# One fp32 product for the attention values in place of three fp16 ones, in a two-layer transformer kernel

## The chip, the cores and the metric

The kernel runs on one core of one Trainium2 chip. The metric is device time in microseconds (us). A core has five engines with instruction streams of their own: TensorE (PE in the profile; PEld are its weight loads), VectorE (DVE), ScalarE (ACT), GpSimd (POOL) and SyncE (SP). They meet only at semaphores.

## The reference, cut to what matters

`x` and `ctx` are (32, 128, 128) in fp32. Four blocks follow each other, each added to `x`:

```python
x = x + xattn0(layernorm(x), ctx)          # 16 heads of 8
x = x + ffn0(layernorm(x))                 # 32 experts, 4 chosen per token
x = x + xattn1(layernorm(x), ctx, mask)    # 16 heads of 64, masked
x = x + ffn1(layernorm(x))                 # 8 experts, 2 chosen, one shared
# both attentions, per batch and head:
scores = einsum('bhqd,bhkd->bhqk', Q, K) / sqrt(head_dim)
attn = softmax(scores)                     # second: times the key mask, renormalised
out = einsum('bhqk,bhkd->bhqd', attn, V)   # then @ Wo
```

## The kernel before, in words

The four blocks run one after the other: `attention0` (about 50 to 310 us), `experts0` with its routing (to about 736 us, overlapping the first preparations of the next), `attention1` (about 715 to 1230 us), `ffn` (to the end). Tokens lie on the 128 partitions.

Both attentions walk over 64 steps `s`: batch `b = s // 2` of 32, half `j = s % 2`, so 8 heads a step. Four batches form a group. In every step one batch half is at each of these stages, several steps apart, and the order in which each engine meets them is written out in one loop per engine (lines 239, 281, 382, 426 for the first, 639, 700, 792, 859 for the second):

- maxima: products of queries and keys (L168; L573), and a reduction on VectorE for the row maxima (L354; L767). They are transposed on TensorE and copied by ScalarE as fp16 (L303; L691).
- scores, transposed, with the negative maxima added inside the product (L152; L556 and L559).
- ScalarE reads the scores twice: once to fp32 `probs` (L296; L663), once to fp16 `p_hi` (L297; L664). GpSimd subtracts, `p_lo = probs - p_hi` in fp16 (L438; L862).
- values: per head three fp16 products add up in one fp32 PSUM bank, `p_hi*v_hi`, `p_hi*v_lo`, `p_lo*v_hi` (L194 to L196; L591 to L593). The probabilities are the stationary side (128 by 128), the values the moving one: 9 columns in the first attention, 65 in the second, the last being ones (or the mask), which gives the denominator. To keep `p_lo` out of fp16's smallest numbers, the exponent is lifted by ln 64 (`lifted`), which the division takes out again.
- VectorE divides (L360, L364; L775, L777, L783), TensorE transposes (L201; L629), ScalarE copies (L288; L697), TensorE projects (L205, L206; L635, in fp32), VectorE adds to `x` (L371; L740).

Between these stand the projections of the next group ("fills"): for each, TensorE computes, ScalarE copies the upper half out and VectorE subtracts for the lower one. For the values these are `v_hi` (L277; L685) and `v_lo` (L343; L755). The first attention has one PSUM bank for fills and spreads 5 kinds over 8 steps; the second has a ring of three banks whose order `work1` and `places1` fix; a bank is free when its last reader has counted in `s_free`.

What the steps around the values wait for: in the first attention `values(s - 3)` waits for `s_plo`, and in the first half of a batch for `s_x`, the residual add of the batch before, since values, transposes and projection share one bank. ScalarE's exponentials wait for `s_plo` of three steps before. In the second attention the values are cut into two parts of 4 heads, `values(s - 1, 0)` and `values(s - 1, 1)`, with other work between them; each waits for `s_att`, VectorE's division of the part before, since both use the one bank PV.

GpSimd also has a queue of its own in the second attention: it fetches the rows that the experts wrote (L849, an indirect DMA, four for each batch, two in each step up to the last group), and VectorE adds them to `x` (`combine`, L715) in every second step, ahead of its reduction of the maxima. In that queue the subtraction for `p_lo` stands first in each step:

```python
if 0 <= s < NP:
    pool.wait_ge(s_exp_hi, s + 1)
    nc.gpsimd.tensor_tensor(p_lo[:, s % 3, :], probs[:, s % 2, :], p_hi[:, s % 3, :],
                            ALU.subtract).then_inc(s_plo, 1)
g, at = divmod(s + 21, 8)
if 1 <= g < G:
    for k in (0, 1) if at % 2 == 0 else (2, 3):
        fetch(g * GB + at // 2, k)
```

`fetch(b, 0)` waits until the batch two before has been combined.

Of the kernel before, what the change touches and what calls it, by code (L numbers as in the profile page):

```python
# [3 lines left out]

# [14 lines left out]
P = 128  # L19
H = 16  # L20
# [7 lines left out]
LIFT = 64.0  # L28
LN_LIFT = math.log(LIFT)
# [6 lines left out]
NPR = 3  # L36
# [16 lines left out]
def attention0(nc, mem, psum, x_all, ctx_all, const, w, dram):  # L53
# [4 lines left out]
    lifted = LN_LIFT / scale  # L58
# [16 lines left out]
    v_hi, v_lo = sb("v_hi", [P, NB0, GB, H, D0 + 1], F16), sb("v_lo", [P, NB0, GB, H, D0 + 1], F16)  # L75
    negmax, negmax_t = sb("negmax", [P, 2, H]), sb("negmax_t", [H, 4, P], F16)
    probs = sb("probs", [P, NPR, 1024])
    p_hi, p_lo = sb("p_hi", [P, RING0, 1024], F16), sb("p_lo", [P, RING0, 1024], F16)
# [7 lines left out]
    s_fill, s_hi, s_lo = sem("fill"), sem("hi"), sem("lo")  # L86
# [4 lines left out]
    s_sc, s_exp_hi, s_plo, s_pv = sem("scores"), sem("exp_hi"), sem("p_lo"), sem("pv")  # L91
    s_rden, s_att, s_att_mm, s_att_t, s_out, s_x = (sem(n) for n in ("rden", "att", "att_mm", "att_t", "out", "x"))

    with nc.Block() as block:

        @block.sync
        def _(sp):
            def spill_queries(g):
                sp.wait_ge(s_lo, 5 * g + 3)
                if g >= 2:  # L100
                    sp.wait_ge(s_spread, SPREADS * 16 * (g - 1))
                sp.dma_start(narrow_q[g % 2], q_hl[:, :, :]).then_inc(s_spill_q, 16)

            def spill_keys(g):
                sp.wait_ge(s_lo, 5 * g + 4)
                sp.dma_start(narrow_k[g % 2], k_hl[:, :, :]).then_inc(s_spill_k, 16)
# [36 lines left out]
        def _(pe):  # L143
            def scores(s):
                b, j = divmod(s, 2)
                tok = slice(b % GB * P, (b % GB + 1) * P)
                par = b // GB % NB0
                pe.wait_ge(s_row[b % 4], 16 * (b // 4 + 1))
                if s >= 2:
                    pe.wait_ge(s_exp_hi, s - 1)  # L150
# [21 lines left out]
            def transpose_maxima(b, s):  # L172
                pe.wait_ge(s_max, 2 * b + 2)
                if b:
                    pe.wait_ge(s_nmt, b)
                if n := fills_before(s):
                    pe.wait_ge(s_lo, n)
                nc.tensor.transpose(F_BANK[0:H, 0:P], negmax[:, b % 2, :], ident[:]).then_inc(s_nmt_mm, 1)

            def values(s):  # L180
                b, j = divmod(s, 2)
                par = b // GB % NB0
                if s % 8 == 0:
                    pe.wait_ge(s_lo, 5 * (s // 8) + 5)
                pe.wait_ge(s_plo, s + 1)
                if j == 0 and b:
                    pe.wait_ge(s_x, b)
                for r in (2 * j, 2 * j + 1):
                    for i in range(4):
# [3 lines left out]
                        hi, lo = v_hi[:, par, b % GB, h, :], v_lo[:, par, b % GB, h, :]  # L193
# [14 lines left out]
            def fill(s):  # L208
                g, kind = fill_of(s)
                n = 5 * g + kind  # L210
                if n:
                    pe.wait_ge(s_lo, n)
# [46 lines left out]
        def _(act):  # L259
            def fill(s):  # L260
# [13 lines left out]
                else:  # L274
                    if g >= NB0:
                        act.wait_ge(s_pv, 8 * (g - NB0) + 8)
                    nc.scalar.activation(v_hi[:, g % NB0, :, :, 0:D0].rearrange("p j h d -> p (j h) d"),  # L277
                                         F_BANK.rearrange("p (h d) -> p h d", d=D0), ACT.Copy).then_inc(s_hi, 1)

            act.wait_ge(s_set, 1)  # L280
            for s in range(FIRST, LAST):
# [7 lines left out]
                if 0 <= s < NP:  # L289
                    act.wait_ge(s_sc, s + 1)  # L290
                    if s >= NPR:
                        act.wait_ge(s_plo, s - NPR + 1)
                    if s >= RING0:
                        act.wait_ge(s_pv, s - RING0 + 1)
                    pair = T_BANK[:, 2 * (s % 2):2 * (s % 2) + 2, :].rearrange("p a n -> p (a n)")
                    nc.scalar.activation(probs[:, s % NPR, :], pair, ACT.Exp, scale=scale)  # L296
                    nc.scalar.activation(p_hi[:, s % RING0, :], pair, ACT.Exp, scale=scale).then_inc(s_exp_hi, 1)  # L297
                if even and 0 <= s + LM0 - 2 < NP:
# [4 lines left out]
                    nc.scalar.activation(negmax_t[:, b % 4, :], F_BANK[0:H, 0:P], ACT.Copy, bias=lifted).then_inc(s_nmt, 1)  # L303
# [8 lines left out]
        def _(dve):  # L312
# [17 lines left out]
            def lower(s):  # L330
                g, kind = fill_of(s)
                n = 5 * g + kind
                dve.wait_ge(s_hi, n + 1)
# [8 lines left out]
                else:  # L342
                    last_ = nc.vector.tensor_tensor(  # L343
                        v_lo[:, g % NB0, :, :, 0:D0].rearrange("p j h d -> p (j h) d"),
                        F_BANK.rearrange("p (h d) -> p h d", d=D0),
                        v_hi[:, g % NB0, :, :, 0:D0].rearrange("p j h d -> p (j h) d"), ALU.subtract)
# [32 lines left out]
            nc.vector.memset(v_lo[:, :, :, :, D0], 0.0)  # L379
            nc.vector.memset(v_hi[:, :, :, :, D0], 1.0).then_inc(s_set, 1)  # L380
# [24 lines left out]
        def _(pool):  # L405
# [20 lines left out]
            for s in range(FIRST, LAST):  # L426
# [64 lines left out]
def attention1(nc, mem, psum, x_all, ctx_all, const, w, rows_y, chosen):  # L491
# [5 lines left out]
    lifted = LN_LIFT / scale  # L497
# [17 lines left out]
    v_hi, v_lo = sb("v_hi", [P, 2, GB, H, HD + 1], F16), sb("v_lo", [P, 2, GB, H, HD + 1], F16)  # L515
    negmax, negmax_t = sb("negmax", [P, 2, P]), sb("negmax_t", [P, 2, P], F16)
    probs = sb("probs", [P, 2, 1024])
    p_hi, p_lo = sb("p_hi", [P, 3, 1024], F16), sb("p_lo", [P, 3, 1024], F16)
# [9 lines left out]
    s_mm, s_max, s_sc, s_exp_hi, s_plo, s_pv = (sem(n) for n in ("max_mm", "max", "scores", "exp_hi", "p_lo", "pv"))  # L528
# [6 lines left out]
    with nc.Block() as block:  # L535

        @block.tensor
        def _(pe):
# [4 lines left out]
            def scores(s):  # L543
# [3 lines left out]
                if s:  # L547
                    pe.wait_ge(s_exp_hi, s)
# [28 lines left out]
            def values(s, part):  # L577
                b, j = divmod(s, 2)
                par = b // GB % 2
                if part == 0:  # L580
                    pe.wait_ge(s_plo, s + 1)
# [5 lines left out]
                for i in range(4):  # L587
                    h = 2 * (4 * j + i) + part
                    o, q = PV[:, i * (HD + 1):(i + 1) * (HD + 1)], lane(part, i)
                    hi, lo = v_hi[:, par, b % GB, h, :], v_lo[:, par, b % GB, h, :]  # L590
# [64 lines left out]
        def _(act):  # L655
            def exponentials(s):
                act.wait_ge(s_sc, s + 1)
                if s >= 2:
                    act.wait_ge(s_plo, s - 1)
# [3 lines left out]
                nc.scalar.activation(probs[:, s % 2, :], pair, ACT.Exp, scale=scale)  # L663
                nc.scalar.activation(p_hi[:, s % 3, :], pair, ACT.Exp, scale=scale).then_inc(s_exp_hi, 1)  # L664

            def shared(item):
# [13 lines left out]
                elif kind == "v":  # L680
                    if n[0] >= 2:
# [3 lines left out]
                    nc.scalar.activation(v_hi[:, n[0] % 2, t, half * 8:half * 8 + 8, 0:HD],  # L685
                                         o.rearrange("p (h d) -> p h d", d=HD), ACT.Copy,
                                         scale=mask[:, b:b + 1]).then_inc(s_upper[bank], 1)
                elif kind == "nmt":
                    if n >= 2:
                        act.wait_ge(s_sc, 2 * (n - 2) + 2)  # L690
                    nc.scalar.activation(negmax_t[:, n % 2, :], o[:, 0:P], ACT.Copy, bias=lifted).then_inc(s_free[bank], 1)  # L691
# [16 lines left out]
        def _(dve):  # L708
# [22 lines left out]
            def shared(item):  # L731
# [3 lines left out]
                if kind in ("nmt", "att"):  # L735
# [5 lines left out]
                else:  # L741
                    uppers = sum(1 for i, (bk, c) in place.items()
                                 if bk == bank and c <= count and i[0] in ("x", "c", "q", "k", "v"))
# [7 lines left out]
                elif kind == "v":  # L751
                    t, half = divmod(n[1], 2)
                    b = n[0] * GB + t
                    heads = slice(half * 8, half * 8 + 8)
                    last_ = nc.vector.scalar_tensor_tensor(  # L755
                        v_lo[:, n[0] % 2, t, heads, 0:HD], o.rearrange("p (h d) -> p h d", d=HD), mask[:, b:b + 1],
                        v_hi[:, n[0] % 2, t, heads, 0:HD], ALU.mult, ALU.subtract)
# [28 lines left out]
            nc.vector.memset(negmax[:, :, :], 0.0)  # L786
            nc.vector.memset(v_lo[:, :, :, :, HD], 0.0).then_inc(s_set, 1)
# [23 lines left out]
        def _(pool):  # L811
# [28 lines left out]
            def column(g):  # L840
                if g >= 2:
                    pool.wait_ge(s_pv, 2 * (8 * (g - 2) + 8))
                nc.gpsimd.tensor_copy(v_hi[:, g % 2, :, :, HD],
# [15 lines left out]
            for s in range(FIRST, LAST):  # L859
                if 0 <= s < NP:  # L860
                    pool.wait_ge(s_exp_hi, s + 1)
                    nc.gpsimd.tensor_tensor(p_lo[:, s % 3, :], probs[:, s % 2, :], p_hi[:, s % 3, :],  # L862
                                            ALU.subtract).then_inc(s_plo, 1)
# [1113 lines left out]
```

## Time and profile before

| | |
|---|---|
| time, median of 3 runs | 1423.77 us (1422.42 to 1429.88) |
| the profiled execution | 1421.58 us, its span 1419.8 us |
| TensorE busy | 914.3 us, 64% |
| TensorE weight loads busy | 693.6 us, 49% |
| VectorE busy | 797.4 us, 56% |
| ScalarE busy | 621.0 us, 44% |
| GpSimd busy | 742.9 us, 52% |
| mean granted TensorE clock | 0.812 |

An engine's busy time is the time in which one of its instructions ran; weight loads run beside products and are counted apart. The granted clock is a share of TensorE's full speed of 2.4 GHz: 0.50 is 1.2 GHz, and a mean between the two is a mixture of the two levels. In the rows, `A<-B` is what an instruction writes and reads, `xN` how many are merged in the row, and a bracket `[t <-X]` says that the engine stood idle for t us before it until X released it.

### The profile page before, as it was taken

To read this page: it belongs to the slowest core of one execution; us is meant where nothing else is said; L and a number is where in the kernel's file an instruction comes from. 1 tells how busy PE (TensorE), PEld (TensorE's weight loads), DVE (VectorE), ACT (ScalarE), POOL (GpSimd) and SP (SyncE) were. 2 spreads that over 40 slices of the span, in tenths; PEclk is the share of its full clock that TensorE was granted. 3 is DMA by queue.
4 is the path that set the end of the run, shared out by engine and by line. 5 is a ranking of instruction groups with operands and counts; after the bars stand their busy time and mean duration, and the time that the engine had idled before them with its cause. 6 is when DMAs were issued, how large, how long until landed. Compare 5 with 4: busy or idle time off the path is not lost. (4 is left out here: it accounts for less than half of the span.)

```text
span 1419.8 us, 28344 instructions
## 1 busy us (share of the span) xinstructions
PE 914.3 (64%) x10526; PEld 693.6 (49%) x10526; DVE 797.4 (56%) x1987; ACT 621.0 (44%) x965; POOL 742.9 (52%) x630
## 2 busy tenths in 40 slices
PE   2487777851001039993378777787777897472998
PEld 1356666540000029992135455555555666371786
DVE  3456555425546515552387666666666775367565
ACT  1166666642201016662155545445555664311454
POOL 1267775656777744445666565646465434120454
PEclk9978987755555559997689899989988999855999
DMA  4211122018111257762100000000000000100001
GB/s 131 79 55 47 54 61 60 12 35 220 43 43 43 91 160 201 201 197 82 37 23 20 16 16 18 18 15 18 16 16 17 2 2 2 29 10 0 9 22 30
DMA packets 100546, 76.41 MB, mean 54 GB/s; under 512 B 13045, under 2 KB 91810, under 8 KB 100418
## 3 DMA queue, kind: packets, MB, share of 16 engines
q1 hardware_dynamic: 61506, 43.04, 10.9%
q0 software_dynamic: 8192, 16.79, 3.9%
q10 hardware_dynamic: 30720, 14.82, 3.6%
q8 instruction: 86, 1.41, 0.4%
q14 instruction: 42, 0.34, 0.1%
HBM read 42.78 MB, written 31.59 MB: 52 GB/s over the span
## 5 line engine op out<-in xcount | busy, mean ns | idle before, releaser
L862 POOL TENSOR_TENSOR p_lo_a<-probs_a,p_hi_a 128x1024 f16<-128x1024 f32 x64 | 136.2, 2129 | 212.3 <-ACT p_hi_a L664 211.8
L438 POOL TENSOR_TENSOR p_lo_a<-probs_a,p_hi_a 128x1024 f16<-128x1024 f32 x64 | 136.3, 2129 | 89.7 <-ACT p_hi_a L297 89.6
L1288 POOL DMA_INDIRECT rows_x<-rows_r,index_r x128 | 135.6, 1059 | 54.0 <-issue 39.7
L849 POOL DMA_INDIRECT fetched_a<-rows_y,chosen_row x128 | 123.3, 963 | 43.6 <-issue 27.0
L591 PE MATMUL psum<-v_hi_a,p_hi_a 128*128 128x65 f16 x512 | 63.6, 198 | 77.9 <-DVE att_a L783 77.5
L767 DVE TENSOR_REDUCE negmax_a<-psum 128x8 f32<-128x1024 f32 x64 | 78.2, 1222 | 60.3 <-PE psum L573 37.4
L1789 POOL TENSOR_TENSOR w_lo_f<-weighted_f,w_hi_f 128x512 fp32r<-128x512 f32 x40 | 51.9, 1297 | 94.1 <-ACT w_hi_f L1731 94.1
L1443 POOL TENSOR_TENSOR h_lo_t<-hidden_t,h_hi_t 96x512 f16<-96x512 f32 x48 | 55.3, 1153 | 81.0 <-ACT h_hi_t L1415 81.0
L591 PEld LDWEIGHTS psum<-v_hi_a,p_hi_a 128*128 128x128 f16 x512 | 47.0, 98 | 99.6 <-DVE att_a L783 91.2
L354 DVE TENSOR_REDUCE negmax_a<-psum 128x8 f32<-128x1024 f32 x64 | 78.2, 1222 | 24.5 <-PE psum L168 24.4
L296 ACT ACTIVATE probs_a<-psum 128x1024 f32<-128x1024 f32 x64 | 65.5, 1024 | 48.6 <-PE psum L152 48.5
L1074 PE MATMUL psum<-ident_x,rows_r 128*128 128x128 f16 x64 | 8.3, 310 | 115.5 <-DVE rows_r L1171 115.5
L664 ACT ACTIVATE p_hi_a<-psum 128x1024 f16<-128x1024 f32 x64 | 66.6, 1041 | 0.0
L556 PE MATMUL psum<-q_a_a,k_a_a 64*128 64x128 f16 x512 | 61.9, 238 | 6.8 <-ACT p_hi_a L664 6.7
L663 ACT ACTIVATE probs_a<-psum 128x1024 f32<-128x1024 f32 x64 | 65.8, 1028 | 0.0
L715 DVE SCALAR_TENSOR_TENSOR x_all<-fetched_a,chosen_share,x_all 128x128 f32<-128x128 f32 x128 | 47.9, 374 | 31.6 <-DMA fetched_a<-rows_y,chosen_row 28.2
L297 ACT ACTIVATE p_hi_a<-psum 128x1024 f16<-128x1024 f32 x64 | 65.6, 1024 | 0.0
L635 PEld LDWEIGHTS psum<-wo,att_t_a 128*128 128x128 f32 x512 | 63.0, 195 | 5.2 <-issue 1.5
L635 PE MATMUL psum<-wo,att_t_a 128*128 128x128 f32 x512 | 63.7, 278 | 0.8 <-ACT att_t_a L697 0.8
L1074 PEld LDWEIGHTS psum<-ident_x,rows_r 128*128 128x128 f16 x64 | 6.2, 141 | 116.5 <-DVE rows_r L1171 109.8
L678 ACT ACTIVATE q_a_a<-psum 128x512 f16<-128x512 f32 x64 | 37.9, 602 | 57.2 <-PE psum L613 45.1
L592 PE MATMUL psum<-v_lo_a,p_hi_a 128*128 128x65 f16 x512 | 62.8, 197 | 0.0
(344 smaller groups left out, 3483.0 us busy)
## 6 DMA issues: line engine op xcount, KB each, us to landing
listed_t<-rows_x SPq DMA_DIRECT2D x96, 128.0 KB, 2.5
rows_y<-result_t ACTq DMA_DIRECT2D x48, 256.0 KB, 2.3
q_pad_a<-narrow_q SPq DMA_DIRECT2D x64, 64.0 KB
k_x_a<-narrow_k SPq DMA_DIRECT2D x24, 128.0 KB
rows_x<-zeros_r SPq DMA_DIRECT2D x17, 128.0 KB
narrow_q<-q_hl_a SPq DMA_DIRECT2D x8, 256.0 KB, 2.0
narrow_k<-k_hl_a SPq DMA_DIRECT2D x8, 256.0 KB, 2.0
rows_x<-rows_r,index_r POOLq DMA_INDIRECT x128
```

Of the source, the lines that this page charges most:

```text
L296: nc.scalar.activation(probs[:, s % NPR, :], pair, ACT.Exp, scale=scale)
L297: nc.scalar.activation(p_hi[:, s % RING0, :], pair, ACT.Exp, scale=scale).then_inc(s_exp_hi, 1)
L354: nc.vector.tensor_reduce(negmax[:, b % 2, 8 * j:8 * j + 8], M_BANK.rearrange("p r (i k) -> p (r i) k", k=P), AX.X, ALU.max, negate=True). ...
L438: nc.gpsimd.tensor_tensor(p_lo[:, s % RING0, :], probs[:, s % NPR, :], p_hi[:, s % RING0, :], ALU.subtract).then_inc(s_plo, 1)
L591: nc.tensor.matmul(o, p_hi[:, s % 3, q], hi, start=True, stop=False)
L635: last_ = nc.tensor.matmul(o[:, 0:D], att_t[:, m * P:(m + 1) * P], w["wo"][:, m, :], start=m == 0, stop=m == 7)
L663: nc.scalar.activation(probs[:, s % 2, :], pair, ACT.Exp, scale=scale)
L664: nc.scalar.activation(p_hi[:, s % 3, :], pair, ACT.Exp, scale=scale).then_inc(s_exp_hi, 1)
L767: nc.vector.tensor_reduce(out, M_BANK.rearrange("p a (i k) -> p a i k", k=P), AX.X, ALU.max, negate=True).then_inc(s_max, 1)
L849: nc.gpsimd.indirect_dma_start(fetched[:, b % 2, k, :], None, rows_y, bass.IndirectOffsetOnAxis(ap=chosen["row"][:, b, k:k + 1], axis=0)). ...
L862: nc.gpsimd.tensor_tensor(p_lo[:, s % 3, :], probs[:, s % 2, :], p_hi[:, s % 3, :], ALU.subtract).then_inc(s_plo, 1)
L1288: nc.gpsimd.indirect_dma_start(rows_x, bass.IndirectOffsetOnAxis(ap=index[:, g * GB + t, k:k + 1], axis=0), rows[:, g % 2, t, :, :].rearra ...
```

## The change

In both attentions ScalarE takes one exponential, to fp32 (`probs`, a ring of 4 in the first and of 3 in the second), and the values are kept in one fp32 tile `v_x`. Each head has one product of the two in fp32. `p_hi`, `p_lo`, `v_hi`, `v_lo`, the subtractions that made the lower halves and the lift of the exponent go. `s_exp` takes the place of `s_exp_hi` and `s_plo`; in the first attention a new semaphore `s_v` counts the values' fills, which VectorE no longer touches, and `await_fills` splits the waits between `s_lo` and `s_v`; in the second ScalarE's copy of the values counts in `s_free` itself. The core of the diff, the first attention and then what differs in the second:

```diff
+            def await_fills(n):
+                if n:
+                    pe.wait_ge(s_lo, 4 * (n // 5) + n % 5)
+                if n >= 5:
+                    pe.wait_ge(s_v, n // 5)
...
             def values(s):
...
-                    pe.wait_ge(s_lo, 5 * (s // 8) + 5)
-                pe.wait_ge(s_plo, s + 1)
+                    pe.wait_ge(s_v, s // 8 + 1)
+                pe.wait_ge(s_exp, s + 1)
...
-                        nc.tensor.matmul(o, p_hi[:, s % RING0, q], hi, start=True, stop=False)
-                        nc.tensor.matmul(o, p_hi[:, s % RING0, q], lo, start=False, stop=False)
-                        last_ = nc.tensor.matmul(o, p_lo[:, s % RING0, q], hi, start=False, stop=True)
+                        last_ = nc.tensor.matmul(o, probs[:, s % RING0, q], v_x[:, par, b % GB, h, :], start=True, stop=True)
...
-                    if s >= NPR:
-                        act.wait_ge(s_plo, s - NPR + 1)
                     if s >= RING0:
                         act.wait_ge(s_pv, s - RING0 + 1)
...
-                    nc.scalar.activation(probs[:, s % NPR, :], pair, ACT.Exp, scale=scale)
-                    nc.scalar.activation(p_hi[:, s % RING0, :], pair, ACT.Exp, scale=scale).then_inc(s_exp_hi, 1)
+                    nc.scalar.activation(probs[:, s % RING0, :], pair, ACT.Exp, scale=scale).then_inc(s_exp, 1)
...
-                if 0 <= s < NP:
-                    pool.wait_ge(s_exp_hi, s + 1)
-                    nc.gpsimd.tensor_tensor(p_lo[:, s % RING0, :], probs[:, s % NPR, :], p_hi[:, s % RING0, :],
-                                            ALU.subtract).then_inc(s_plo, 1)
...
-    v_hi, v_lo = sb("v_hi", [P, 2, GB, H, HD + 1], F16), sb("v_lo", [P, 2, GB, H, HD + 1], F16)
+    v_x = sb("v_x", [P, 2, GB, H, HD + 1])
...
-                    nc.tensor.matmul(o, p_hi[:, s % 3, q], hi, start=True, stop=False)
-                    nc.tensor.matmul(o, p_hi[:, s % 3, q], lo, start=False, stop=False)
-                    last_ = nc.tensor.matmul(o, p_lo[:, s % 3, q], hi, start=False, stop=True)
+                    last_ = nc.tensor.matmul(o, probs[:, s % 3, q], v_x[:, par, b % GB, h, :], start=True, stop=True)
...
-                if kind in ("nmt", "att"):
+                if kind in ("nmt", "att", "v"):
                     return
```

## Rows read from the trace of the kernel before

**Rows 1.** The page, part 2: span in 40 slices, granted TensorE clock in tenths.

```profile
PEclk9978987755555559997689899989988999855999
```

**Rows 2.** Windows: busy us (x instructions) by engine, granted clock, DMA share, GB/s.

```profile
70.00:310.00 240.00, 188.71 (x2477) 142.77 (x2477) 122.29 (x224) 150.41 (x219) 157.75 (x94) 0.79 0.14 43
780.00:1098.00 318.00, 247.18 (x3149) 169.87 (x3147) 209.72 (x500) 159.90 (x248) 175.95 (x149) 0.89 0.07 17
1098.00:1164.00 66.00, 59.07 (x865) 42.88 (x864) 49.85 (x120) 42.53 (x67) 27.64 (x20) 0.97 0.01 2
1164.00:1230.00 66.00, 48.70 (x855) 40.30 (x853) 34.01 (x96) 32.47 (x46) 23.44 (x11) 1.00 0.01 2
```

**Rows 3.** Waits of TensorE, 70 to 310 us: us in total, times, longest us.

```profile
PE psum L194 <- DVE x_all L371: 23.5, 30, 1.3
...
PE psum L227 <- ACT negmax_t_a L303: 5.9, 6, 1.1
```

**Rows 4.** Waits of all engines, 780 to 1098 us.

```profile
POOL p_lo_a L862 <- ACT p_hi_a L664: 120.4, 31, 6.5
...
PE psum L591 <- DVE att_a L783: 56.1, 32, 2.9
```

**Rows 5.** Groups by line: busy us, mean ns of one | idle before, releaser.

```profile
L438 POOL TENSOR_TENSOR p_lo_a<-probs_a,p_hi_a 128x1024 f16<-128x1024 f32 x64 | 136.3, 2129 | 89.7 <-ACT p_hi_a L297 89.6
...
L664 ACT ACTIVATE p_hi_a<-psum 128x1024 f16<-128x1024 f32 x64 | 66.6, 1041 | 0.0
L663 ACT ACTIVATE probs_a<-psum 128x1024 f32<-128x1024 f32 x64 | 65.8, 1028 | 0.0
...
L755 DVE SCALAR_TENSOR_TENSOR v_lo_a<-psum,mask,v_hi_a 128x512 f16<-128x512 f32 x64 | 46.1, 748 | 19.9 <-ACT v_hi_a L685 19.6
```

**Rows 6.** Timeline, weight loads, first attention: start us, us, engine, line.

```profile
147.11 0.10 PEld L194 LDWEIGHTS psum<-v_hi_a,p_hi_a 128*128 128x128 f16 x1 [0.58 <-issue]
...
147.70 0.10 PEld L196 LDWEIGHTS psum<-v_hi_a,p_lo_a 128*128 128x128 f16 x1
```

**Rows 7.** Timeline of weight loads, first attention, fp32 weights, full clock.

```profile
179.42 0.19 PEld L234 LDWEIGHTS psum<-wv_hi,c_hi_a 128*128 128x128 f32 x1 [1.24 <-issue]
179.53 0.19 PEld L235 LDWEIGHTS psum<-wv_lo,c_hi_a 128*128 128x128 f32 x1
```

**Rows 8.** Timeline, weight loads with 8 moving columns, and one window there.

```profile
1253.85 0.33 PEld L1505 LDWEIGHTS psum<-gate_lo,x_hi_f 128*128 128x128 f32 x1
1254.06 0.33 PEld L1506 LDWEIGHTS psum<-gate_hi,x_lo_f 128*128 128x128 f32 x1
...
1256.00:1260.00 4.00, 4.00 (x20) 4.00 (x21) 3.93 (x20) 0.60 (x1) 1.37 (x3) 0.50 0.02 4
```

**Rows 9.** TensorE, second attention: output projection; values, first and last of 12.

```profile
899.81 1.95 PE L635 MATMUL psum<-wo,att_t_a 128*128 128x128 f32 x16
...
914.96 0.20 PE L591 MATMUL psum<-v_hi_a,p_hi_a 128*128 128x65 f16 x1 [0.75 <-DVE att_a L783]
...
915.30 0.20 PE L593 MATMUL psum<-v_hi_a,p_lo_a 128*128 128x65 f16 x1
```

**Rows 10.** Timeline, second attention: reduction of maxima, its products, one fetch.

```profile
782.49 1.21 DVE L767 TENSOR_REDUCE negmax_a<-psum 128x8 f32<-128x1024 f32 x1
...
902.59 0.39 PE L573 MATMUL psum<-k_a_a,q_a_a 64*128 64x128 f16 x8
...
903.30 1.02 POOL L849 DMA_INDIRECT fetched_a<-rows_y,chosen_row  x1 [0.31 <-issue]
...
904.91 1.23 DVE L767 TENSOR_REDUCE negmax_a<-psum 128x8 f32<-128x1024 f32 x1 [1.40 <-remote]
...
1095.20 1.23 DVE L767 TENSOR_REDUCE negmax_a<-psum 128x8 f32<-128x1024 f32 x1 [1.25 <-remote]
...
1160.70 0.39 PE L573 MATMUL psum<-k_a_a,q_a_a 64*128 64x128 f16 x8
...
1161.13 1.23 DVE L767 TENSOR_REDUCE negmax_a<-psum 128x8 f32<-128x1024 f32 x1 [0.52 <-PE psum L573]
```

More of the change, by code:

```diff
@@ L3 @@
 from contextlib import ExitStack
-import math
 import numpy as np
@@ L27 @@
 TINY = 1e-37
-LIFT = 64.0
-LN_LIFT = math.log(LIFT)
 NONE = -1e30
@@ L35 @@
 FILL0 = 16
-NPR = 3
 NB0 = 3
@@ L74, in attention0 @@
     nothing, unit = sb("nothing", [1, 1536], F16), sb("unit", [1, 512], F16)
-    v_hi, v_lo = sb("v_hi", [P, NB0, GB, H, D0 + 1], F16), sb("v_lo", [P, NB0, GB, H, D0 + 1], F16)
+    v_x = sb("v_x", [P, NB0, GB, H, D0 + 1])
     negmax, negmax_t = sb("negmax", [P, 2, H]), sb("negmax_t", [H, 4, P], F16)
-    probs = sb("probs", [P, NPR, 1024])
-    p_hi, p_lo = sb("p_hi", [P, RING0, 1024], F16), sb("p_lo", [P, RING0, 1024], F16)
+    probs = sb("probs", [P, RING0, 1024])
     rden, att, att_t = sb("rden", [P, H]), sb("att", [P, D]), sb("att_t", [P, D])
@@ L85, in attention0 @@
     s_set, s_stats, s_mv, s_var, s_rstd, s_xhat = (sem(n) for n in ("set", "stats", "mv", "var", "rstd", "xhat"))
-    s_fill, s_hi, s_lo = sem("fill"), sem("hi"), sem("lo")
+    s_fill, s_hi, s_lo, s_v = sem("fill"), sem("hi"), sem("lo"), sem("v")
     s_spill_q, s_spill_k, s_spread = sem("spill_q"), sem("spill_k"), sem("spread")
@@ L90, in attention0 @@
     s_mm, s_max, s_nmt_mm, s_nmt = sem("max_mm"), sem("max"), sem("nmt_mm"), sem("nmt")
-    s_sc, s_exp_hi, s_plo, s_pv = sem("scores"), sem("exp_hi"), sem("p_lo"), sem("pv")
+    s_sc, s_exp, s_pv = sem("scores"), sem("exp"), sem("pv")
     s_rden, s_att, s_att_mm, s_att_t, s_out, s_x = (sem(n) for n in ("rden", "att", "att_mm", "att_t", "out", "x"))
@@ L98, in spill_queries @@
             def spill_queries(g):
-                sp.wait_ge(s_lo, 5 * g + 3)
+                sp.wait_ge(s_lo, 4 * g + 3)
                 if g >= 2:
@@ L104, in spill_keys @@
             def spill_keys(g):
-                sp.wait_ge(s_lo, 5 * g + 4)
+                sp.wait_ge(s_lo, 4 * g + 4)
                 sp.dma_start(narrow_k[g % 2], k_hl[:, :, :]).then_inc(s_spill_k, 16)
@@ L149, in scores @@
                 if s >= 2:
-                    pe.wait_ge(s_exp_hi, s - 1)
+                    pe.wait_ge(s_exp, s - 1)
                 for r in (2 * j, 2 * j + 1):
@@ L175, in transpose_maxima @@
                     pe.wait_ge(s_nmt, b)
-                if n := fills_before(s):
-                    pe.wait_ge(s_lo, n)
+                await_fills(fills_before(s))
                 nc.tensor.transpose(F_BANK[0:H, 0:P], negmax[:, b % 2, :], ident[:]).then_inc(s_nmt_mm, 1)
@@ L209, in fill @@
                 g, kind = fill_of(s)
-                n = 5 * g + kind
-                if n:
-                    pe.wait_ge(s_lo, n)
+                await_fills(5 * g + kind)
                 b = (s + LM0 - 2) // 2
@@ L276, in fill @@
                         act.wait_ge(s_pv, 8 * (g - NB0) + 8)
-                    nc.scalar.activation(v_hi[:, g % NB0, :, :, 0:D0].rearrange("p j h d -> p (j h) d"),
-                                         F_BANK.rearrange("p (h d) -> p h d", d=D0), ACT.Copy).then_inc(s_hi, 1)
+                    nc.scalar.activation(v_x[:, g % NB0, :, :, 0:D0].rearrange("p j h d -> p (j h) d"),
+                                         F_BANK.rearrange("p (h d) -> p h d", d=D0), ACT.Copy).then_inc(s_v, 1)
             act.wait_ge(s_set, 1)
@@ L332, in lower @@
                 n = 5 * g + kind
-                dve.wait_ge(s_hi, n + 1)
+                if kind == 4:
+                    return
+                dve.wait_ge(s_hi, 4 * g + kind + 1)
                 if kind < 2:
@@ L527, in attention1 @@
     s_full, s_upper, s_free = ([sem(f"{n}{i}") for i in range(RING1)] for n in ("full", "upper", "free"))
-    s_mm, s_max, s_sc, s_exp_hi, s_plo, s_pv = (sem(n) for n in ("max_mm", "max", "scores", "exp_hi", "p_lo", "pv"))
+    s_mm, s_max, s_sc, s_exp, s_pv = (sem(n) for n in ("max_mm", "max", "scores", "exp", "pv"))
     s_den, s_rden, s_att = sem("den"), sem("rden"), sem("att")
@@ L547, in scores @@
                 if s:
-                    pe.wait_ge(s_exp_hi, s)
+                    pe.wait_ge(s_exp, s)
                 for i in range(4):
@@ L580, in values @@
                 if part == 0:
-                    pe.wait_ge(s_plo, s + 1)
+                    pe.wait_ge(s_exp, s + 1)
                     if s % 8 == 0:
@@ L662, in exponentials @@
                 pair = T_BANK.rearrange("p a n -> p (a n)")
-                nc.scalar.activation(probs[:, s % 2, :], pair, ACT.Exp, scale=scale)
-                nc.scalar.activation(p_hi[:, s % 3, :], pair, ACT.Exp, scale=scale).then_inc(s_exp_hi, 1)
+                nc.scalar.activation(probs[:, s % 3, :], pair, ACT.Exp, scale=scale).then_inc(s_exp, 1)
             def shared(item):
@@ L684, in shared @@
                     b = n[0] * GB + t
-                    nc.scalar.activation(v_hi[:, n[0] % 2, t, half * 8:half * 8 + 8, 0:HD],
+                    nc.scalar.activation(v_x[:, n[0] % 2, t, half * 8:half * 8 + 8, 0:HD],
                                          o.rearrange("p (h d) -> p h d", d=HD), ACT.Copy,
-                                         scale=mask[:, b:b + 1]).then_inc(s_upper[bank], 1)
+                                         scale=mask[:, b:b + 1]).then_inc(s_free[bank], 1)
                 elif kind == "nmt":
@@ L690, in shared @@
                         act.wait_ge(s_sc, 2 * (n - 2) + 2)
-                    nc.scalar.activation(negmax_t[:, n % 2, :], o[:, 0:P], ACT.Copy, bias=lifted).then_inc(s_free[bank], 1)
+                    nc.scalar.activation(negmax_t[:, n % 2, :], o[:, 0:P], ACT.Copy).then_inc(s_free[bank], 1)
                 else:
@@ L742, in shared @@
                     uppers = sum(1 for i, (bk, c) in place.items()
-                                 if bk == bank and c <= count and i[0] in ("x", "c", "q", "k", "v"))
+                                 if bk == bank and c <= count and i[0] in ("x", "c", "q", "k"))
                     dve.wait_ge(s_upper[bank], uppers)
@@ L750, in shared @@
                     last_ = nc.vector.tensor_tensor(lo[:, n[0] % 2, n[1], :], o, hi[:, n[0] % 2, n[1], :], ALU.subtract)
[L751 to L757, printed above, removed]
                 last_.then_inc(s_free[bank], 1)
@@ L784, in attention_out @@
                                         ALU.mult).then_inc(s_att, 1)
-            nc.vector.memset(negmax[:, :, :], 0.0)
-            nc.vector.memset(v_lo[:, :, :, :, HD], 0.0).then_inc(s_set, 1)
+            nc.vector.memset(negmax[:, :, :], 0.0).then_inc(s_set, 1)
             dve.wait_ge(s_set, 1)
```

25 lines of the change are left out of this document (4 added, 21 removed).

## The prediction

> **What bounds the kernel now.** I read the granted clock over the span first, which is below full through both attentions [rows 1], then the stretches of the two attentions, then who waits for whom in each, then the durations of the parts that the change touches, and last the instructions in order of time. No engine bounds the whole. In the first attention (70 to 310 us) TensorE is busy 188.7 of 240 us at a granted clock of 0.79, ScalarE 150.4, GpSimd 157.8, VectorE 122.3 [rows 2]. Of TensorE's 51 idle us, 23.5 are in front of the value products, waiting for the residual add of the batch before, and 5.9 are one of the waits for ScalarE's copy of the transposed maxima, which stands behind the two exponentials [rows 3]. GpSimd's subtraction is waited for almost never: it is three steps ahead of its reader. So TensorE's own work sets the pace here, with some waits in it. In the second attention the stretch from 780 to 1098 us has TensorE busy 247.2 of 318 us at clock 0.89, and 56.1 of the 71 idle us wait for VectorE's normalised result before the second half of the values; GpSimd itself idles 120.4 us waiting for the second exponential [rows 2, 4]. So there VectorE's lateness and TensorE's work share the pace.
>
> Why VectorE is late there matters. It begins the reduction of the maxima at 904.91, though TensorE's products for it end at 902.98 (902.59 plus 0.39) and VectorE had been idle 1.40 us; the second row fetch of that step is being issued on GpSimd from 903.30 to 904.32 [rows 10]. Once the fetches are over the gap vanishes: products end at 1161.09, reduction begins at 1161.13 [rows 10]. The step period falls with it: from 782.49 to 1095.20 there are 37 steps, 8.45 us each; from 1095.20 to 1161.13 ten steps, 6.59 us each [rows 10].
>
> **The change, part by part.** Both attentions run 64 steps of 8 heads.
>
> *Removed.* Per step one exponential on ScalarE (1.04 us) and the subtraction on GpSimd (2.13 us), and 64 subtractions for the values on VectorE (0.75 us) in the second attention, 8 in the first [rows 5]. In engine time that is some 133 us of ScalarE, 272 of GpSimd, 53 of VectorE, and none of it is the engine that sets the pace, so it is worth only the waits that it shortens. The lift of 64 in the exponent and two memsets go: nothing. The ring of probabilities goes from a ring of 3 or 2 fp32 buffers beside 4 or 3 fp16 ones to one of 4 or 3 fp32 ones, whose reader is as far behind as before: nothing. An exponential costs the same written as fp32 or fp16 (1028 against 1041 ns, rows 5), so the one that stays is not dearer. The values' evacuation alone now frees its bank: that shortens a wait by the 0.75 us of VectorE, which I count in the idle time below.
>
> *Added: the fp32 product.* A step issues 24 fp16 load-and-multiply pairs for the values now. In the first attention (9 columns) they follow each other from 147.11 to 147.70, 23 intervals of 26 ns, so 0.62 us a step; in the second (65 columns) from 914.96 to 915.30, 11 intervals of 31 ns, so 0.74 us [rows 6, 9]. An fp32 product appears in the trace as two loads and two multiplies: the output projection issues 8 and shows 16 records in 1.95 us [rows 9], 0.11 us each. There the moving side is 128 columns wide, so this row alone doesn't say whether load or multiply sets the 0.11. Two others do: loads of 128 fp32 columns with 128 moving columns in one pass come every 0.11 us (179.42, 179.53) at full clock [rows 7], and with only 8 moving columns every 0.21 us (1253.85, 1254.06) at clock 0.50 [rows 8]. So the load of 128 fp32 weights is the price, whatever the width: 0.11 us at full clock, 0.21 at half. Eight heads by two loads are 16 by 0.11 = 1.76 us a step at full clock and 3.4 at half. The value products thus go from 0.62 to 1.76 us, and from 0.74 to 1.76. The low end for this unknown is that such a load is as cheap as an fp16 one, 16 by 0.026 = 0.42 us; no row of an fp32 load of 128 columns is below 0.11, so I take 0.11.
>
> The Trainium skill, page "TensorE: Matmul & The Clock Gate", section "Back-to-back issue gap", prices a matmul by its moving columns, with a floor of about 60 cycles up to 64 columns, which would make the change a gain (16 by 25 ns, an estimate from that page, is 0.40 us in the first attention against 0.62 now, some 14 us less over 64 steps). The fp32 loads every 0.11 and 0.21 us beside 8 to 128 columns speak against it, so I go by the rows.
>
> *First attention, sum.* 240 us by 64 steps is 3.75 us: busy 2.95, idle 0.80 [rows 2]. Take out the values: 2.33 of other work. The new values at the same clock: 1.76 / 0.79 = 2.23. Idle: the wait for the add (23.5 / 64 = 0.37) stays, since reduction, projection and add are not shortened; the waits for ScalarE mostly go with the exponential; I take 0.55. New step 2.33 + 2.23 + 0.55 = 5.11, which is 1.36 more, by 64 = **+87 us**. The ends are set by the clock. At full clock throughout: 2.33 x 0.79 + 1.76 + 0.5 = 4.10, +22 us. At 0.6: 1.84 / 0.6 + 1.76 / 0.6 + 0.3 = 6.3, +163 us. I leave the clock as it is, because more continuous work and emptier work pull against each other.
>
> *Second attention, sum.* With fetches, 8.45 us a step: busy 247.2 / 318 of it, 6.57, idle 1.88, of which 1.49 (56.1 by 37.6 steps) waits for VectorE [rows 2, 4]. Without the values 5.83 at clock 0.89, or 5.19 at full. New: ScalarE answers 1.04 us sooner, VectorE has 0.75 less in most steps, and the values themselves now run 0.5 us longer per half while VectorE normalises, so most of the 1.49 closes; the engine is steadier, so I take clock 0.92: 5.64 + 1.91 + 0.35 idle = 7.9 us, 0.55 less, by 42 steps (37 and the five before them) = -23 us. Without fetches, ten steps: busy 0.895 of 6.59 = 5.90 at 0.97, 5.16 without values, new 5.16 + 1.81 + 0.2 = 7.2, +6 us: here TensorE is all but full, and the product is paid. The last 11 steps have no projections to fill; their period (66 us by some 11 to 12, about 5.6) is a loop of scores, first value half, transposes, ScalarE's copy and exponential: minus 1.03 plus 0.51 = -0.5 each, -5 us. Together **-22 us**.
>
> *Moved.* GpSimd's queue had the subtraction, which waits for the exponential, in front of every pair of fetches and of the normalisation of the next group. Without it, fetches wait only for the combining of two batches before, so all four of a batch are issued in one run right after it, about 4 by 1.33 us (1.02 and 0.31 of issue at 903.30 [rows 10]), in every second step, in place of two by two. I count this at nothing beside the closing above: the reduction that now starts late would start before the run. Bounds: all of the difference between 8.45 and 6.59 back (-1.9 a step, -78 us in 42 steps), or the hold made longer, as the last rival has it, +67 us in place of -23.
>
> Sum: 1421.58 us of the profiled execution (span 1419.8) + 87 - 22 = 1486.6. The median shown, 1423.77, is 2.2 above it, so I predict **1488 us**.
>
> **Rivals.**
> *The clock sinks (1609 us).* From 1256 to 1260 us TensorE is busy 4.00 of 4.00 us, yet at clock 0.50: loads with 8 moving columns keep it busy without raising the clock [rows 8]. The new first attention spends two fifths of its step so. With 0.6 in the first attention (+163) and 0.8 in the second (5.19 / 0.8 + 2.2 + 0.2 = 8.9, +19 over 42 steps, +5 for the rest) it is +187. Against it: scores and maxima in the same step are full work.
> *The clock rises and the gaps close (1393 us, faster).* In the second attention the idle gaps are what the change attacks; if the clock goes to full and only 0.3 us idle is left, a step is 5.19 + 1.76 + 0.3 = 7.25, -1.2 by 42 = -50, +4 and -5 for the rest, and +22 in the first: -29. It decides from a mean clock of about 0.93 in the first attention (there 3.87 + 0.5 = 4.4, +41, which the -50 just beats). For it: the stretch without fetches runs at 0.97 and the last at 1.00 [rows 2]. Against it: the first attention is at 0.79 with the same kind of loop. The Trainium skill, same page, section "Why this matters for your kernels", says that continuous TensorE work keeps the high clock; the row at 4.00 busy and 0.50 [rows 8] does not bear that out for loads with few columns. The cheap load (0.42 us) ends on the same side: 2.33 + 0.42 + 0.6 = 3.35, -26, and more in the second.
> *The fetches hold VectorE longer (1577 us).* Now 1.9 us are lost in the step at 904.91 and 1.49 a step show as TensorE's wait. A run of 5.3 us once in two steps is 2.65 a step; with the same share of 1.49 to 1.9 it shows as 2.1, with the other 0.39 idle 2.5: 5.64 + 1.91 + 2.5 = 10.05, +1.6 by 42 = +67, with +87, +6, -5: +155. For it: the delay follows the fetches and goes with them. Against it: the reduction comes before the run.
>
> **Chances.** Forecast 0.55 (its own range 1450 to 1545), sinking clock 0.13, rising clock and closed gaps 0.20, longer hold 0.12. About 0.5% (7 us) is what a measurement can tell from no change. Faster 0.19 (the second rival nearly whole), same 0.06 (the foot of the forecast and of that rival), slower 0.75. The range 1400 to 1590 takes in the forecast, the longer hold, the upper part of the rising clock and the lower part of the sinking one.
>
> **What would show it.** Value products of the first attention: 16 loads 0.11 us apart, 1.7 us a step at full clock; if 0.03 to 0.05 apart, the price was wrong. The first attention should take about 325 us in place of 240, with TensorE busy over 85%; the second should shrink from 8.45 to about 7.9 us a step where fetches run, and lengthen slightly from the end of the fetches to the last fills. TensorE's wait for the normalised result should fall below a third of its 56 us. Fetches should stand in runs of four. The forecast is wrong if the first attention grows by less than 40 us, or the second grows at all.

## The result, and the profile after

The changed kernel takes 1526.2 us (median of 4 runs, 1519.84 to 1529.58) against 1423.1 for the kernel before beside it: 1.073 times as long, 95% interval 1.065 to 1.081. The prediction was 1488 us, slower. The profiled execution took 1528.44 us, its span is 1526.7 us. Ratios here and below count a kernel's fast runs alone, those within 1.5% of its fastest, which leaves out some runs 1.5 to 2.5% slower and three far outliers (1876, 1991 and 4612 us), so that a ratio can differ from the quotient of the medians.

The granted clock over the span (the page, part 2) against [rows 1]:

```profile
PEclk9966666555555555589985799999999999855899
```

The windows of the same stages, columns as in [rows 2]: the first attention, now from 70 to 445 us, then the second with fetches, without, and its end.

```profile
70.00:445.00 375.00, 346.77 (x1962) 300.92 (x1960) 118.02 (x216) 98.92 (x156) 21.74 (x30) 0.62 0.09 27
915.00:1189.00 274.00, 252.93 (x2927) 199.02 (x2926) 187.08 (x470) 133.66 (x217) 96.18 (x113) 1.00 0.08 19
1189.00:1269.00 80.00, 77.55 (x921) 61.10 (x920) 50.23 (x123) 40.34 (x65) 5.87 (x9) 1.00 0.01 2
1269.00:1340.00 71.00, 56.05 (x624) 50.02 (x623) 25.87 (x80) 18.67 (x29) 0.00 (x0) 0.87 0.03 7
```

The reader is to see two opposite movements. The first attention grew from 240 to 375 us, TensorE busy 92% of it, its clock down from 0.79 to 0.62. The second attention's long middle runs at clock 1.00, where it was 0.89. Its 64 reductions of the maxima (min/median/max of one, then first and last start) span 482.6 us before and 443.0 after, 39.6 less:

```profile
L767 DVE TENSOR_REDUCE negmax_a<-psum x64: 1211/1224/1226, 717.8 to 1200.4; 128x8 f32<-128x1024 f32 x64
```

```profile
L734 DVE TENSOR_REDUCE negmax_a<-psum x64: 1190/1224/1226, 852.9 to 1295.9; 128x8 f32<-128x1024 f32 x64
```

I call this the stretch below. The value products of the first attention, in order of time; the first row of loads is at full clock, the second at half, and the third is the 16 products at full clock:

```profile
181.80 1.86 PEld L191 LDWEIGHTS psum<-v_x_a,probs_a 128*128 128x128 f32 x16 [0.91 <-issue]
...
191.66 3.49 PEld L191 LDWEIGHTS psum<-v_x_a,probs_a 128*128 128x128 f32 x16 [0.91 <-issue]
...
204.28 1.92 PE L191 MATMUL psum<-v_x_a,probs_a 128*128 128x9 f32 x16 [0.69 <-DVE x_all L358]
```

Sixteen loads: (1.86 - 0.19) / 15 = 0.11 us apart at full clock, (3.49 - 0.33) / 15 = 0.21 at half, as in [rows 7, 8].

In the second attention TensorE's wait for VectorE's normalised result, 56.1 us in [rows 4], is

```profile
PE psum L570 <- DVE att_a L750: 14.3, 19, 0.9
```

That is below a third, as predicted. The row fetches now stand in runs of four, and this reduction begins 0.03 us after its products end (927.22 + 0.35), where the one in [rows 10] was 1.9 us late. A run of fetches, then the reduction behind it and its products:

```profile
921.49 0.99 POOL L815 DMA_INDIRECT fetched_a<-rows_y,chosen_row  x1 [2.69 <-DVE x_all L689]
922.78 0.94 POOL L815 DMA_INDIRECT fetched_a<-rows_y,chosen_row  x1 [0.30 <-issue]
...
925.27 0.95 POOL L815 DMA_INDIRECT fetched_a<-rows_y,chosen_row  x1 [0.30 <-issue]
...
927.60 1.23 DVE L734 TENSOR_REDUCE negmax_a<-psum 128x8 f32<-128x1024 f32 x1 [2.48 <-PE psum L553]
...
927.22 0.35 PE L553 MATMUL psum<-k_a_a,q_a_a 64*128 64x128 f16 x6 [0.62 <-issue]
```

The balance of the two profiled spans is 1526.7 - 1419.8 = 106.9 us: first attention +135, second -40 in its stretch, some +10 behind its last exponential (203.0 us before, 212.6 after), and 2 between the last reduction and the last exponential. Of these ten, 8 stand between the last exponential and the end of the last projection. The clock there is 0.69, where it was 1.00, and that projection now runs at half clock (16 records in 3.75 us, 1.95 in [rows 9]):

```profile
1330.02 3.75 PE L612 MATMUL psum<-wo,att_t_a 128*128 128x128 f32 x16 [0.78 <-ACT att_t_a L671]
```

### The profile page after: what moved, and what is told of

It is laid out like the page before. It is cut to its first block and busy times, and to the rows that moved or that the text cites. A ratio compares the mean times of both kernels' runs of the same rounds, so it can differ in the third digit from the quotient of the medians.

```text
span 1526.7 us, 26003 instructions
## 1 busy us (share of the span) xinstructions
PE 1106.8 (72%) x9502; PEld 910.8 (60%) x9502; DVE 750.5 (49%) x1913; ACT 516.7 (34%) x837; POOL 468.6 (31%) x502
## 5 line engine op out<-in xcount | busy, mean ns | idle before, releaser
L191 PEld LDWEIGHTS psum<-v_x_a,probs_a 128*128 128x128 f32 x1024 | 183.6, 273 | 34.6 <-issue 29.6
L191 PE MATMUL psum<-v_x_a,probs_a 128*128 128x9 f32 x1024 | 180.0, 314 | 18.7 <-DVE x_all L358 18.7
L570 PE MATMUL psum<-v_x_a,probs_a 128*128 128x65 f32 x1024 | 142.0, 282 | 29.2 <-DVE att_a L750 28.2
L570 PEld LDWEIGHTS psum<-v_x_a,probs_a 128*128 128x128 f32 x1024 | 126.7, 194 | 45.6 <-DVE att_a L750 36.8
L1250 POOL DMA_INDIRECT rows_x<-rows_r,index_r x128 | 135.9, 1062 | 55.7 <-issue 39.5
L347 DVE RECIPROCAL rden_a<-psum 128x16 f32<-128x16 f32 x32 | 8.2, 258 | 182.8 <-PE psum L191 182.8
L167 PEld LDWEIGHTS psum<-k_x_a,q_pad_a 128*128 128x128 f16 x512 | 52.9, 140 | 30.5 <-DVE negmax_a L341 18.0
L167 PE MATMUL psum<-k_x_a,q_pad_a 128*128 128x128 f16 x512 | 63.5, 300 | 8.1 <-DVE negmax_a L341 4.5
```

What stands on the lines that cost most here:

```text
L167: last_ = nc.tensor.matmul(M_BANK[:, r % 2, i * P:(i + 1) * P], q_pad[:, par, r, i, tok], k_x[:, par, r, tok], start=True, stop=True)
L191: last_ = nc.tensor.matmul(o, probs[:, s % RING0, q], v_x[:, par, b % GB, h, :], start=True, stop=True)
L570: last_ = nc.tensor.matmul(o, probs[:, s % 3, q], v_x[:, par, b % GB, h, :], start=True, stop=True)
L1250: nc.gpsimd.indirect_dma_start(rows_x, bass.IndirectOffsetOnAxis(ap=index[:, g * GB + t, k:k + 1], axis=0), rows[:, g % 2, t, :, :].rearra ...
```

## The experiments

**The two attentions apart.** The kernel before with one of its two attention functions taken from the changed one.

```diff
- def attention1(...)   # three fp16 products
+ def attention1(...)   # one fp32 product; attention0 as before
```

> The first attention is the old one (three fp16 products), the second is the new one (one fp32 product). My theory: the change's loss is all in the first attention (+135 us from the start of its steps to their end) and the second attention gains about 39 us (from its first to its last exponential 480 us before, 441 after), so this kernel takes about 1423 - 37 = 1386 us, 2.5% faster than before. Rival: the second attention's gain was a by-product of something earlier in the changed kernel (another phase of the clock, fetches begun at another time), then it is within 10 us of before.

Measured 1390.2 us against 1410.3 for the kernel before beside it, ratio 0.988 (0.983 to 0.993). The stretch is 443.1 us, 39.5 less, as in the changed kernel, and the profiled span is 32 us shorter. By time the gain is 1.2%, less than the 2.5% expected: the expectation set out from 1423 us for the kernel before, whose runs lay between 1395 and 1430 here.

> The first attention is the new one, the second the old. My theory: +135 us, about 1558 us, with the first attention from 70 to 445 us at a mean clock of about 0.62. If the parts did not add up, it would differ from before by something other than 103 + 37 = 140 us.

Measured 1565.9 us (four runs, 1541.8 to 1572.8), ratio 1.104 (1.094 to 1.114), its first attention 375 us at clock 0.62. The loss is all there and does not depend on the second.

The stretch is read from one trace for each kernel, so its spread matters. With the old second attention, left as it was, it is 482.6 us in the kernel before, 487.7 here and 472.4 in the kernel with wide fp16 products below. With the changed one, left as it is, five traces have 437.2 to 443.1. The gain is clear, some 29 to 51 us; a difference of 5 or 10 us between two stretches is not.

**Load price or clock?** More moving columns in each value product of the changed first attention, all else the same:

```diff
- last_ = nc.tensor.matmul(o, probs[:, s % RING0, q], v_x[:, par, b % GB, h, :], start=True, stop=True)
+ at = (b % GB * H + h) * (D0 + 1)
+ n = min(120, GB * H * (D0 + 1) - at)
+ o = PV[:, h * (D0 + 1):h * (D0 + 1) + n]
+ row = v_x[:, par, :, :, :].rearrange("p j h d -> p (j h d)")
+ last_ = nc.tensor.matmul(o, probs[:, s % RING0, q], row[:, at:at + n], start=True, stop=True)
```

> The changed kernel, but in the first attention each fp32 value product streams 120 moving columns (of the values behind its own head) in place of 9; the surplus columns land in places of the bank that a later product overwrites or nobody reads, so nothing but TensorE's columns changes. Two loads of 128 fp32 weights take 0.11 us each at full clock and 120 fp32 columns stream within that. Theory that the loss has two terms, load price and a clock that sank because the engine was busy without columns: the clock in the first attention rises from 0.62 to 0.85 or more and the first attention shrinks from 375 to 270 to 300 us, the whole to about 1430 to 1455 us, though TensorE has more to multiply. Rival, that the clock follows something else (busy time, power): the clock stays near 0.62 or sinks, and the time stays at 1526 or rises by up to 30 us.

> As the one with 120 columns, but with 57, so the columns fill half of the load time. Theory of columns: between the changed kernel and the wide one, about 1450 to 1500 us. Rival: no change from 1526 us.

Measured 1417.1 us with 120 columns (ratio to before 1.008, 1.005 to 1.012) and 1451.9 with 57 (1.036, 1.029 to 1.043); the changed kernel has 1.073. The windows from 70 us to the end of the first attention, 120 columns and then 57:

```profile
70.00:342.00 272.00, 232.46 (x1956) 197.73 (x1954) 115.77 (x214) 97.14 (x155) 21.76 (x30) 1.00 0.12 37
```

```profile
70.00:366.00 296.00, 261.34 (x1953) 224.31 (x1953) 115.25 (x214) 97.08 (x155) 21.75 (x30) 0.87 0.11 34
```

Thirteen times the columns, and the first attention is 103 us shorter. The clock is 0.62, 0.87 and 1.00 with 9, 57 and 120 columns, so the rival of busy time or power is refuted: more to multiply raised the clock. The times, 1417 and 1452 us, lie below and at the lower end of what was expected.

Of the 135 us lost, 103 go when the clock is full. The other 32 (272 against 240) are not yet the price of the loads, because the kernel before spends its 240 us at 0.79. Against its 221 us at 0.98, shown further below, the loads cost 51 us (272 less 221), less what the removed work gave back.

Then the loads, at the same number of columns: only every second head has its product, over 18 columns, so half the heads are weighted with a neighbour's probabilities.

```diff
+ if i % 2:
+     continue
+ o = PV[:, h * (D0 + 1):(h + 2) * (D0 + 1)]
+ last_ = nc.tensor.matmul(o, probs[:, s % RING0, q],
+                          v_x[:, par, b % GB, h:h + 2, :].rearrange("p h d -> p (h d)"), start=True, stop=True)
```

> The changed kernel, but in the first attention only every second head has its fp32 product, over 18 columns (its own values and the neighbour's), so half the heads are weighted with a neighbour's probabilities: 8 loads of fp32 weights a step in place of 16, with the same number of moving columns. If the loads set the price, 0.88 us a step at full clock goes, and the first attention, 375 us in the changed kernel, falls to 265 to 300 us, all to 1415 to 1455 us. Rival, that the products' columns or the waits around them made the loss: it stays above 340 us.

Measured 1389.8 us, ratio 0.977 (0.969 to 0.986), below what I had expected:

```profile
70.00:313.00 243.00, 210.06 (x1453) 170.77 (x1450) 116.79 (x214) 95.92 (x155) 21.75 (x30) 0.80 0.14 42
```

Eight loads fewer a step take 132 of the 135 us back. By their price at full clock they are 56 of these (64 steps by 8 by 0.11 us, an estimate); the rest comes with the clock, 0.80 in place of 0.62. So the loads are the cause of both terms, and the waits beside them are not. Each load went together with its multiply: which of the two sets the 0.11 us, this run does not tell apart.

**Does it hold for the fp16 products?** The kernel before, with 57 columns in each fp16 value product of the first attention (same edit, for `v_hi` and `v_lo`).

> The kernel before, with nothing changed but that each fp16 value product of the first attention streams 57 columns in place of 9 (24 ns at full clock, inside the 26 ns at which the loads follow each other). If columns are what the clock goes by, the first attention's mean clock rises from 0.79 to 0.9 or more and its 240 us shrink to 205 to 225, all to 1385 to 1405 us. Rival, that the clock there falls in the waits and not for lack of columns: within 5 us of before.

Measured 1399.1 us against 1415.5, ratio 0.984 (0.976 to 0.991). The first attention takes 221 us at clock 0.98, where [rows 2] has 240 at 0.79:

```profile
70.00:291.00 221.00, 163.12 (x2477) 125.07 (x2477) 120.56 (x224) 149.41 (x219) 157.95 (x94) 0.98 0.15 47
```

**Where the second attention's gain is from.** The kernel with only the second attention changed, and one removed load put back at a time.

```diff
+ nc.scalar.activation(spare[:, s % 3, :], pair, ACT.Exp, scale=scale)
  nc.scalar.activation(probs[:, s % 3, :], pair, ACT.Exp, scale=scale).then_inc(s_exp, 1)
```

> The kernel with the old first and the new second attention (which took 443 us from its first to its last reduction of the maxima, where the kernel before takes 483), and in the second attention a second exponential of 1.03 us to a tile that nobody reads. If ScalarE's shorter chain was what made the second attention faster, the stretch goes back to 470 us or more. My theory gives it a small part where TensorE is not full (in the last steps 1 us each, some 10 us, and little elsewhere): 445 to 458 us.

The stretch is 450.2 us, 7 more; the time is 1397.8 against 1418.8 (ratio 0.985, 0.979 to 0.991), not to be told from the one without it (0.988). Of the 7 us, six lie in the last three intervals between reductions, 21.4 us in place of 15.4, where the clock sinks to 0.58 for 11 us:

```profile
1157.00:1168.00 11.00, 10.93 (x99) 10.00 (x95) 3.54 (x9) 2.43 (x3) 0.00 (x0) 0.58 0.00 0
```

The twelve steps before them take 28.3, 27.2 and 25.5 us for four, and 28.0, 27.2 and 25.5 without the second exponential. Elsewhere two groups of four are 1.6 us longer, at a clock of 0.8 in one step of each, and the first group is 2.6 shorter. My "1 us each in the last steps" is not borne out: where the clock is full, the second exponential costs at most 0.3 us in four steps. Whether it brought on the lower clock is not shown.

```diff
  for s in range(FIRST, LAST):     # GpSimd
+     if 0 <= s < NP:
+         pool.wait_ge(s_exp, s + 1)
+         if s >= 3:
+             pool.wait_ge(s_idle, s - 2)
+         nc.gpsimd.tensor_tensor(spare[:, s % 3, :], still[:, :], still[:, :], ALU.subtract).then_inc(s_idle, 1)
      g, at = divmod(s + 21, 8)    # and the fetches
```

> The same kernel, with GpSimd waiting for the exponential in every step and doing a subtraction of the old size (2.1 us, over a tile that nobody changes) ahead of its row fetches. If the place of the fetches, two in each step after the exponential, is what held VectorE's reductions 1.3 to 2 us, the delay comes back and the stretch is 470 us or more. Rival, that ScalarE's or VectorE's lighter load made the gain: it stays at 443 to 450.

The stretch is 478.2 us, and the time 1419.9 us is that of the kernel before (1418.8, ratio 1.003, 0.999 to 1.006): nearly all of the gain is gone. The late reduction is back: this one begins 0.7 us after the end of the second fetch (807.28 + 0.95), VectorE idle 0.97 us before it.

```profile
803.96 1.90 POOL L852 TENSOR_TENSOR spare_a<-still_a 128x1024 f16<-128x1024 f32 x1 [5.57 <-ACT probs_a L658]
806.00 0.97 POOL L836 DMA_INDIRECT fetched_a<-rows_y,chosen_row  x1
807.28 0.95 POOL L836 DMA_INDIRECT fetched_a<-rows_y,chosen_row  x1 [0.30 <-issue]
...
808.96 1.23 DVE L754 TENSOR_REDUCE negmax_a<-psum 128x8 f32<-128x1024 f32 x1 [0.97 <-remote]
```

With GpSimd's wait alone, without the subtraction:

> The same kernel, with GpSimd only waiting for the exponential of the step ahead of its fetches, no subtraction. The fetches stand two in each step, 2.1 us earlier than in the one with the subtraction. If two by two is what costs, the stretch is 470 us or more; if it is their place after the products of the maxima, it is between, 445 to 465 us.

The stretch is 438.1 us, below both of the ranges that I had given and inside the 437.2 to 443.1 of the kernels without the wait. The time is 1381.6 us (ratio 0.974, 0.969 to 0.980), though the fetches are two by two again. So neither their pairing nor the wait costs; two microseconds of work ahead of them do, by the fetches' later place in the step. And the same without any fp32 product, the kernel before with the two swapped:

```diff
  for s in range(FIRST, LAST):     # GpSimd, attention1 of the kernel before
+     g, at = divmod(s + 21, 8)    # the fetches of the step, moved up
+     ...
      if 0 <= s < NP:
          pool.wait_ge(s_exp_hi, s + 1)
          nc.gpsimd.tensor_tensor(p_lo[:, s % 3, :], ...)
```

> The kernel before, both attentions with fp16 halves, and only the order of GpSimd's queue in the second attention changed: the fetches of a step ahead of its subtraction. If the fetches' place makes the gain, this has it without the fp32 product: 443 to 460 us for the stretch and 1385 to 1400 us in all, where the kernel before takes 483 and 1410 to 1423. Rival, that the gain needs the lighter ScalarE and VectorE: within 5 us of before.

The stretch is 450.2 us and the time 1386.6 against 1418.8 (ratio 0.980, 0.973 to 0.987). Of the 40 us, 32 are to be had by the order of one queue, with three fp16 products (22 to 37, by which of the three traces with the old second attention one takes).

The lateness of a reduction is its start less the end of its products, or less the moment when VectorE was free, whichever came later. Added up over the reductions while fetches run, it is 44 us in the kernel before (790 to 1096 us, 36 reductions, 33 of them over 0.5 us late) and 22 us with GpSimd's work ahead of the fetches (33, 20 late). It is 3.4 us in the changed kernel (40, four late by 0.7), 3.5 with the wait alone (39, none) and 2.6 with the queue swapped (37, two late). What the swap gives a step is in part clock: from 772 to 1050 us TensorE is busy 6.1 us and idle 1.6 us a step at clock 0.94, where [rows 2] has 6.75 and 1.93 at 0.89.

**The best of it.** The wide fp16 products in the first attention, the one fp32 product and the waiting GpSimd in the second.

> The best parts together: the old first attention with 57 columns in each fp16 value product, the new second attention with GpSimd's wait for the exponential ahead of its fetches (438 us for the stretch, 1382 us in all with the narrow first attention). By my theory the two gains add up: 1345 to 1370 us, 3.5 to 5% under the kernel before. Rival, that the wider products don't raise the clock: 1378 to 1386 us.

Measured 1362.9 us (1356 to 1368), ratio 0.963 (0.959 to 0.968): faster than both kernels, by 3.7% than the one before. The gains add up as expected.

## Why the prediction was right or wrong

Right: direction, mechanism and place. The fp32 load of 128 weights is 0.11 us at full clock and 0.21 at half, beside 9 columns as beside 8 or 128, and the loads carry the loss (half of them, 132 us less). The first attention loses, the second gains.

Too small by 38 us, and partly saved by luck: the first attention lost 48 us more than forecast, the second gained 18 more in its stretch, and 10 us behind it were not in the sum.

The first of these is the miss: **the step "I leave the clock as it is"** in the sum of the first attention. With 2.33 of other work and 2.23 for the values at 0.79 I had 5.11 us a step; it is 375 / 64 = 5.86 at 0.62. At full clock the same working had 4.10, and 120 columns give 272 / 64 = 4.25. At 0.62 it gives 3.60 / 0.62 = 5.81 busy and with the 0.44 idle 6.25, which is 0.4 too much, so not all of the busy time stretches with the clock. The rival of the sinking clock, with 0.6, had 6.3. The row that should have decided was on the table [rows 8]: TensorE busy 4.00 of 4.00 us at 0.50 beside 8 columns. I took it for a bound and then let "more continuous work" balance it; in the two wide kernels the same loads with more columns brought the clock back, at a lower busy share.

The page "TensorE: Matmul & The Clock Gate" of the Trainium skill, section "Why this matters for your kernels", asks to keep TensorE busy; here it was busy 92% at 0.62. From the table in the section "Back-to-back issue gap" of the same page in the Trainium skill I had worked out a gain; but that table is for a product by itself, and the section says that in a stream of loads and products both set the spacing. The trace agrees: 0.11 us per load, whatever the columns.

Second attention: forecast -22, measured -40 in the stretch (29 to 51 by the spread of the traces). My step before was miscounted: between 782.49 and 1095.20 lie 36 steps, not 37, so 8.69 us each and not 8.45. With fetches I had 7.9 us a step; four steps take 29.1 to 29.6, so 7.3. The clock again: 1.00, not 0.92. I take it that the 65 fp32 columns beside each load and the closed gaps do this; with the gaps back, in the kernel with GpSimd's work ahead of the fetches, it is 0.92, and no run changed the columns here. At 1.00 the sum is 5.19 + 1.76 = 6.95 and 0.35 idle. Without fetches I had 7.2 against 6.6, measured 28.0 / 4 = 7.0: right.

The last steps were forecast 0.5 us shorter each, for the exponential that goes. The last eight intervals between exponentials take 43.4 us against 41.6, so 0.2 longer each, at clock 1.00 in both kernels. TensorE is busy there 48 of 53 us, where it was 41, so its longer products set the pace and not ScalarE. Behind the last exponential 8 us are lost, in part to the clock of 0.69, which I had not counted. The clock term was wrong in both attentions, in opposite directions.

GpSimd's queue: I counted its order "at nothing beside the closing". The order is most of the closing. ScalarE's shorter chain, which I had named first, shows nothing at full clock: with the second exponential back, four steps there are at most 0.3 us longer. The rival that runs of four fetches hold VectorE longer is refuted: 36 of 40 reductions follow their products or VectorE's work by less than 0.1 us.

Open: what holds VectorE and ScalarE until 0.4 to 0.8 us after a fetch. Between 791 and 1096 us of the kernel before, all 33 late reductions stood so. Yet other work of VectorE started during fetches there, and with the queue swapped some reductions did too. No run told it apart from the place of the fetches, and VectorE's removed subtractions for the values were not tried alone.

## What to carry to other kernels

Price a small product by its weight load, and then ask what the engine's clock does while it loads: a stretch that is busy with few columns can run at half speed, as here from 187 to 199 us of the changed kernel (granted clock 0.50), and the scores and maxima in it run at half speed too. Before giving a product up, widen it: columns that fit under the load cost nothing that showed here, and 57 in place of 9 made the unchanged kernel 1.6% faster. When a change empties an engine that was never waited for, look at what stood behind that work in its queue: swapping two entries there gave 2% without the change.

## What the runs showed of the hardware that was not expected

The granted clock of TensorE had means of 0.62, 0.87 and 1.00 with 9, 57 and 120 fp32 columns beside the same loads, at 92, 88 and 85% busy: the busiest stretch had the lowest clock. An indirect fetch on GpSimd behind 2 us of work, so later in the step, came with reductions on VectorE that began 0.9 to 1.8 us late, 0.4 to 0.8 us after the fetch had ended. Issued some 2 us earlier, or in runs of four, it came with hardly any: of 116 reductions in three traces, six were over 0.5 us late.
